# First experts gather their rows of x by token number and normalise them page by page; the router pass scatters 16 bytes per token

## The diff under test

The router pass no longer scatters rows. It keeps, for each token, 16 bytes (the token's number plus one, the inverse deviation, and minus the mean times it) and scatters those to a new DRAM tensor, info, by slot, after that tensor has been cleared. When all have landed, the table is read back in three groups, VectorE turns the numbers into indices, GpSimd gathers the rows of x (f32, 4 KB each) for one page after the other into four buffers, and ScalarE normalises each page into one of two bf16 buffers, which TensorE transposes as before. Slots that no token fills gather row 0. The buffers of the gathered rows take the room that half of the query and key weights had: the query weights are loaded behind gather 32, and the key weights after the experts, in front of the value weights. The ring of normalised blocks in the router pass shrinks from 12 to 4 buffers, and a block waits there for a transpose instead of a scatter.

```diff
 R_XA = 5
-R_XNA = 12
+R_XNA = 4
 U0, U1 = -20, 4 * NBLK + 28
...
     k.mz = sb("meta_zero", [128, 2 * NPAGE], F32)
+    k.info = sb("info_sb", [128, NBLK, 4], F32)
     shared = len(held)
...
     drop(experts)
-    k.xpg = [sb("xpg", [128, 3, DM], BF16), None]
+    k.xg = sb("xg", [128, 4, DM], F32)
+    k.xpg = [sb("xpg", [128, 2, DM], BF16), None]
+    k.it = sb("it", [128, NPAGE, 4], F32)
+    k.ig = sb("ig", [128, NPAGE], U32)
     k.xsT = [sb("xsT", [128, 2, KC, 128], BF16), None]
...
     k.xn3T = sb("xn3T", [128, 2, KC, 128], BF16)
-    k.wqk = sb("wqk", [128, KC, 2 * DM], BF16)
+    k.wkey = sb("wkey", [128, KC, DM], BF16)
+    k.wq = sb("wq", [128, KC, DM], BF16)
     drop(shared)
...
         c = n // NPAGE
-        q.landed(k.s_xpg, n)
+        i = n % NPAGE
+        if c == 0:
+            q.wait_ge(k.s_xs, i + 1)
+            src = k.xpg[0][:, i % 2, :]
+        else:
+            q.landed(k.s_xpg, i)
+            src = k.xpg[1][:, i % 3, :]
         q.wait_ge(k.s_pge, n - 1)
...
             at = 1024 * (6 + n % 2) + 128 * kk
-            m = t.transpose(k.pt[:, at:at + 128], k.xpg[c][:, n % 3, 128 * kk:128 * kk + 128], k.cb[:, 256:384])
+            m = t.transpose(k.pt[:, at:at + 128], src[:, 128 * kk:128 * kk + 128], k.cb[:, 256:384])
         m.then_inc(k.s_pgT, 1)
...
             g, j = which
-            f0 = 2 * (j // 2) + 8 * (j % 2)
+            f0 = 2 * (j // 2)
+            w = k.wkey if j % 2 else k.wq
             for blk in (2 * g, 2 * g + 1):
...
                 for kk in range(KC):
-                    m = t.matmul(bank(k, out, 256 * a, 256), k.wqk[:, kk, 128 * (f0 + a):128 * (f0 + a + 1)],
+                    m = t.matmul(bank(k, out, 256 * a, 256), w[:, kk, 128 * (f0 + a):128 * (f0 + a + 1)],
                                  k.xnT[:, g % 2, kk, :], start=(kk == 0), stop=(kk == KC - 1))
...
+    def row_tokens(g):
+
+        a, b = GROUPS[g]
+        q.landed(k.s_it[g:g + 1], 0)
+        v.tensor_scalar(k.ig[:, a:b], k.it[:, a:b, 0], -1.0, 0.0, op0=ALU.add, op1=ALU.max).then_inc(k.s_ig, 1)
+
     def gated_bias(i):
...
     v.tensor_copy(k.meta[:, :, :], cf(k, "tok"))
+    v.memset(k.info[:, :, :], 0.0)
+    v.drain()
+    v.tensor_copy(k.info[:, :, 0], k.meta[:, :, 0]).then_inc(k.s_mz, 1)
     route_reset()
...
     q.wait_ge(k.s_tab, 1)
+    for g in range(3):
+        row_tokens(g)
     for i in range(NPAGE):
...
         a.drain()
-        a.activation(k.nmi[:, j, 1:2], k.nmi[:, j, 0:1], AF.Copy, bias=0.0, scale=k.inv[:, 0, j, :])
+        a.copy(k.info[:, b, 1:2], k.inv[:, 0, j, :])
+        a.activation(k.info[:, b, 2:3], k.nmi[:, j, 0:1], AF.Copy, bias=0.0, scale=k.inv[:, 0, j, :])
         a.drain()
-        q.landed(k.s_sc[0], b - R_XNA)
-        a.activation(k.xna[:, b % R_XNA, :], k.xa[:, b % R_XA, :], AF.Identity, bias=k.nmi[:, j, 1:2],
+        q.wait_ge(k.s_tp, b - R_XNA + 1)
+        a.activation(k.xna[:, b % R_XNA, :], k.xa[:, b % R_XA, :], AF.Identity, bias=k.info[:, b, 2:3],
                      scale=k.inv[:, 0, j, :]).then_inc(k.s_xn[0], 1)
...
             router_exp(b // 4 - 2)
+    def norm_page(i):
+
+        q.landed(k.s_it[sum(a <= i for a, _ in GROUPS) - 1:][:1], 0)
+        q.landed(k.s_xg, i)
+        q.wait_ge(k.s_pgT, i - 1)
+        a.activation(k.xpg[0][:, i % 2, :], k.xg[:, i % 4, :], AF.Identity, bias=k.it[:, i, 2:3],
+                     scale=k.it[:, i, 1:2]).then_inc(k.s_xs, 1)
+
+    norm_page(0)
+    norm_page(1)
     evict_page(0)
...
             evict_page(i + 1)
+        if i + 2 < NPAGE:
+            norm_page(i + 2)
         store_ys(i)
...
+    def scatter_info(b):
+
+        p.indirect_dma_start(k.info_d, bass.IndirectOffsetOnAxis(k.slot[:, 0, b:b + 1], 0), k.info[:, b, :],
+                             None).then_inc(k.s_sc[0][b % 4], 16)
+
+    def gather_x(i):
+        q.wait_ge(k.s_ig, sum(a <= i for a, _ in GROUPS))
+        q.wait_ge(k.s_xs, i - 3)
+        p.indirect_dma_start(k.xg[:, i % 4, :], None, k.x_d,
+                             bass.IndirectOffsetOnAxis(k.ig[:, i:i + 1], 0)).then_inc(k.s_xg[i % 4], 16)
+
     def gather_ys(b):
...
         q.wait_ge(k.s_rt, m + 1)
+        if m == 0:
+            q.wait_ge(k.s_mz, 2)
+            q.wait_ge(k.s_izo, 32)
         for b in range(BAT * m, BAT * (m + 1)):
-            scatter(0, b, k.xna[:, b % R_XNA, :])
+            q.wait_ge(k.s_xn[0], b + 1)
+            scatter_info(b)
...
     q.wait_ge(k.s_xn[0], NBLK)
-    q.wait_ge(k.s_xl, 24)
-    p.dma_start(k.wqk[:, :, 0:DM], k.wqkv_d[:, :, 0:DM]).then_inc(k.s_wb[0], 16)
-    q.wait_ge(k.s_xl, 44)
-    p.dma_start(k.wqk[:, :, DM:2 * DM], k.wqkv_d[:, :, DM:2 * DM]).then_inc(k.s_wb[1], 16)
+    for i in range(NPAGE):
+        gather_x(i)
+        if i == 32:
+            p.dma_start(k.wq[:, :, :], k.wqkv_d[:, :, 0:DM]).then_inc(k.s_wb[0], 16)
     q.wait_ge(k.s_xl, NPAGE)
...
             if b == 1:
+                p.dma_start(k.wkey[:, :, :], k.wqkv_d[:, :, DM:2 * DM]).then_inc(k.s_wb[1], 16)
                 p.dma_start(k.wv[:, :, :], k.wqkv_d[:, :, 2 * DM:3 * DM]).then_inc(k.s_wb[2], 16)
...
     y.dma_start(k.meta_d.rearrange("(p a) c -> p (a c)", p=128), k.mz[:, :]).then_inc(k.s_mzo, 16)
+    zero = k.info_d.rearrange("(p a) c -> p (a c)", p=128)
+    for half in range(2):
+        y.dma_start(zero[:, 2 * NPAGE * half:2 * NPAGE * (half + 1)], k.mz[:, :]).then_inc(k.s_izo, 16)
     for b in range(NBLK):
...
     q.landed_upto(k.s_sc[0], NBLK)
+    q.wait_ge(k.s_xe, NBLK)
+    for g, (a, b) in enumerate(GROUPS):
+        y.dma_start(k.it[:, a:b, :],
+                    k.info_d[128 * a:128 * b, :].rearrange("(n p) c -> p n c", p=128)).then_inc(k.s_it[g], 16)
     for i in range(NPAGE):
-        page(0, i)
+        q.wait_ge(k.s_xl, i - 2)
         j = i // 3
```

More of the change, by code:

```diff
@@ L167, in build_nc @@
     k.meta_d = nc.dram_tensor("meta", [NPAGE * 128, 2], F32, kind="ExternalOutput").ap()
+    k.info_d = nc.dram_tensor("info", [NPAGE * 128, 4], F32, kind="ExternalOutput").ap()
     k.wkc_d = nc.dram_tensor("wkc", [16, 128, NE * 512], BF16, kind="ExternalOutput").ap()
@@ L302, in build_nc @@
     k.s_xe = sem("xa_T")
-    k.s_sc = [sems("scatterA", R_XNA), sems("scatterC", 8)]
+    k.s_sc = [sems("infoA", 4), sems("scatterC", 8)]
     k.s_xpg = sems("page_in", 3)
+    k.s_xg = sems("rows_gathered", 4)
+    k.s_xs = sem("rows_normed")
+    k.s_it = sems("info_in", 3)
+    k.s_ig = sem("row_tokens")
+    k.s_izo = sem("info_cleared")
     k.s_pgT = sem("page_turned")
@@ L1178, in load_xa, with page @@
         y.dma_start(k.xa[:, b % R_XA, :], k.x_d[128 * b:128 * b + 128, :]).then_inc(k.s_xa[b % R_XA], 16)
[L1180 to L1183, removed]
+    def page(i):
+        q.wait_ge(k.s_pgT, NPAGE + i - 2)
+        y.dma_start(k.xpg[1][:, i % 3, :], k.xs_d[128 * i:128 * i + 128, :]).then_inc(k.s_xpg[i % 3], 16)
     def weights_again(js):
@@ L1249, in sync_program @@
     for i in range(3):
-        page(1, i)
+        page(i)
     q.landed_upto(k.s_x2o, NBLK)
```

## What the kernel has to compute

```python
x = L0_attn_x                      # (32, 2048, 1024) f32, H = 16 heads, window b = 128
# half a mixture of experts, before and after attention: 8 experts, one per token
def ffn(x):
    logits = x @ router_w + router_b
    probs = softmax(logits); gate = max(probs); idx = argmax(probs)
    return gate * (x @ expert_w[idx] + expert_b[idx])
# local attention: blocks of 128 queries see 3 blocks of keys, |i - j| <= 128
def attn(x):
    q, k, v = split_heads(x @ w_qkv)
    p = softmax(mask(q @ k.T * D ** -0.5))
    return merge_heads(p @ v) @ w_proj + b_proj
x = x + 0.5 * ffn(layernorm(x))    # "first experts"
x = x + attn(layernorm(x))
x = x + 0.5 * ffn(layernorm(x))    # "last experts"
```

## Baseline

| what | before |
|---|---|
| time, median of 3 runs | 2633.73 us (2629.69 to 2636.76) |
| profiled execution, its own time | 2645.79 us |
| its span, slowest core (core 3) | 2643.9 us |
| spans of cores 0 to 3, 4 to 7 (medians) | 2631.2 us, 2568.2 us |
| TensorE busy | 2236.2 us (85%) |
| VectorE busy | 1771.0 us (67%) |
| ScalarE busy | 1279.2 us (48%) |
| GpSimd busy | 1128.9 us (43%) |
| DMA, read and written in HBM | 214.08 MB, 125.18 MB |

### One profiled run, no edit

The page is one execution under the profiler, slowest core; times in us unless marked ns, Lnnn a source line. Parts: engine busy times, 40 slices in busy tenths (PEclk is TensorE's granted clock), DMA queues, the critical chain, the costliest instruction groups (busy, mean ns, idle before and its releaser), DMA issues.

```text
span 2643.9 us, 65042 instructions; the slowest of 8 cores (2560.9 to 2643.9 us)
## 1 busy us (share of the span) xinstructions
PE 2236.2 (85%) x20786; PEld 1411.2 (53%) x20786; DVE 1771.0 (67%) x3830; ACT 1279.2 (48%) x3375; POOL 1128.9 (43%) x1514
## 2 busy tenths in 40 slices
PE   1333399996999999999999999999999998479897
PEld 1222254453666666666666666666666665244453
DVE  2666433333688888888878878878778877556665
ACT  3877322221566555555555555555555555112221
POOL 0222200002455555555555455455455555345454
PEclk9999999998999999999999999999999999699999
DMA  7999667846111112112121121112112106477686
GB/s 174 240 257 255 182 228 232 232 159 156 53 34 50 57 42 65 56 43 66 38 61 50 49 66 49 49 49 63 52 50 61 37 30 191 165 204 249 222 258 204
DMA packets 112993, 315.93 MB, mean 119 GB/s; under 512 B 24288, under 2 KB 24672, under 8 KB 105632
## 3 DMA queue, kind: packets, MB, share of 16 engines
q1 hardware_dynamic: 62992, 159.36, 19.8%
q0 software_dynamic: 39456, 133.80, 18.6%
q10 hardware_dynamic: 10224, 18.62, 1.9%
HBM read 214.08 MB, written 125.18 MB: 128 GB/s over the span
## 4 chain that ended last, share of the span: by engine, by line
PE 63%; DMA 9%; DVE 8%; issue 7%; ACT 5%; DVEq 3%; another core or an unknown queue 3%; POOL 1%; ACTq 1%; SPq 0%; POOLq 0%
PE PS L459 15%; PE PS L535 12%; PE PS L548 8%; PE PS L541 7%; PE PS L495 5%; DMA xa<-x 5%; PE PT L510 4%; PE PS L487 4%; PE PS L563 4%; ACT p L985 2%; PE PT L432 2%; DVE nmin L805 2%; DMA xpg<-xs 1%; DMA ysg<-ys,slot 1%
## 5 line engine op out<-in xcount | busy, mean ns | idle before, releaser
L985 ACT ACTIVATE p<-PS,nmin 128x384 bf16<-128x384 f32 (+1 forms) x1024 | 571.6, 564 | 577.9 <-DVE nmin L805 564.0
L1107 POOL TENSOR_SCALAR p<-p,rec 128x384 bf16<-128x384 bf16 (+1 forms) x1024 | 567.1, 569 | 547.4 <-DVE rec L812 545.3
L805 DVE TENSOR_REDUCE nmin<-PS 128x2 f32<-128x768 f32 (+1 forms) x512 | 469.8, 918 | 267.4 <-PE PS L495 237.0
L535 PE MATMUL PS<-xnT,wqk 128*128 128x256 bf16 x4096 | 492.8, 274 | 7.3 <-ACT vtok L995 2.5
L535 PEld LDWEIGHTS PS<-xnT,wqk 128*128 128x128 bf16 x4096 | 392.0, 98 | 53.5 <-issue 9.6
L459 PE MATMUL PS<-wl,xlT 128*128 x1136 | 264.1, 386 | 26.7 <-DVE yo L798 15.8
L548 PE MATMUL PS<-wp,aT 128*128 128x512 bf16 x1024 | 245.5, 383 | 41.1 <-ACT kT L1003 13.0
L832 DVE COPY pT<-PT 128x768 bf16<-128x768 bf16 (+1 forms) x512 | 272.0, 531 | 7.0 <-PE PT L510 3.7
L459 PE MATMUL PS<-wk,xsT 128*128 x1136 | 261.0, 384 | 1.4 <-issue 1.0
L510 PE MATMUL PT<-cb_sb,p 128*128 128x128 bf16 x2944 | 249.2, 220 | 13.7 <-POOL p L1107 13.1
L541 PE MATMUL PS<-wv,xnT 128*128 128x512 bf16 x1024 | 241.8, 379 | 8.5 <-ACT qT L1001 8.2
(11 more groups left out here) (116 smaller groups left out, 3248.5 us busy)
## 6 DMA issues: line engine op xcount, KB each, us to landing
xa<-x SPq DMA_DIRECT2D x64, 512.0 KB
xb<-x SPq DMA_DIRECT2D x64, 512.0 KB, 4.5
xpg<-xs SPq DMA_DIRECT2D x71, 256.0 KB
ys<-yst ACTq DMA_DIRECT2D x71, 256.0 KB, 3.5
xlg<-xs SPq DMA_DIRECT2D x71, 256.0 KB
wk<-ew POOLq DMA_DIRECT2D x16, 1024.0 KB, 13.6
wkc<-wk SPq DMA_DIRECT2D x16, 1024.0 KB, 6.0
x<-x SPq DMA_DIRECT2D x64, 256.0 KB, 4.6
```

The lines of the kernel that those rows point to most:

```text
L535: m = t.matmul(bank(k, out, 256 * a, 256), k.wqk[:, kk, 128 * (f0 + a):128 * (f0 + a + 1)], k.xnT[:, g % 2, kk, :], start=(kk == 0), stop= ...
L805: v.tensor_reduce(k.nmin[:, u % 4, 2 * pair:2 * pair + 2], bass.AP(k.ps, 1024 * pair, [[4096, 128], [512, 2], [1, w]]), axis=AX.X, op=ALU. ...
L985: a.activation(k.p[:, u % 4, w * h:w * (h + 1)], bank(k, h, 0, w), AF.Exp, bias=k.nmin[:, u % 4, h:h + 1], scale=-1.0, accum_out=k.sums[:, ...
L1107: m = p.tensor_scalar(x, x, k.rec[:, u % 4, h:h + 1], 1.0, op0=ALU.mult, op1=ALU.mult)
```

## Measured

Slower: a run takes 2.1% more time than it did.

The changed kernel takes 2697.86 us (median), against 2636.76 us for the kernel before in the runs beside it: a ratio of 1.0212, with a 95% interval from 1.0172 to 1.0253. It is slower by about 56 us. The ratio compares the executions in which no half of the chip ran at a lower clock than the other, three of the five of the changed kernel.

The account below looks back on a forecast made before the run. Transfers were taken to pace the router pass, and ScalarE's in-order work the page loop. Terms of -11 (earlier expert stage), +8 (page loop, net) and +18 us (key weights) gave +15 us, 2649 us, between 2626 and 2674 us.

Parts of the forecast that it names:

- the expert stage starts 11 us earlier: Start of the first expert stage: some 11 us earlier, from 20 us saved in the router pass against about 9 us of hand-over.
- The page loop: First expert stage: ScalarE's in-order work makes the loop over two pages about 0.3 us longer, 10 us in 71 pages.
- The gathers' DMA load: First expert stage: gathering 4 KB instead of 2 KB a row loads the DMA engines, put at 5 us.
- the wait behind a weight load: First expert stage: TensorE's two waits for pages behind the attention weights, 7 us, should go since gathers run further ahead.
- The router pass: Router pass: dropping 16 MB of row scatters returns at most 36.6 us, ScalarE's copies add 12 us; 20 us gain taken.
- The hand-over: Before the first expert page: reading the table back, gathering rows and normalising the page take about 9 us.
- The key weights: Loading after the experts, ahead of the value weights, on the expert-output gathers' queue: third gather about 20 us longer, 18 us net.

## Review

### Why the prediction was wrong, and where it was right

The forecast was 2649 us, 15 us slower, and the measured time is 2697.86 us against 2636.76 us before, a ratio of 1.0212 (1.0172 to 1.0253), some 56 us slower. The direction was right, the size was not. The forecast was a sum of three terms: the expert stage starts 11 us earlier, its page loop costs 8 us net, and the key weights cost 18 us. Measured, as medians of the cores, the stage starts 14.7 us later, is 30.6 us longer, and attention is 10.4 us longer. Two steps failed. The 16-byte scatters had no price, and cost what the row scatters had cost; and the loop over two pages was put too short, 8.1 us instead of 8.5.

The main cause of the loss is the first expert stage, where a normalisation on ScalarE was put into a chain that ScalarE runs in order: the stage went from 288.5 to 319.1 us. Two runs show it from both sides. With the stores issued by SyncE, so that ScalarE no longer waits for the bias to issue them, the changed kernel's stage took 295.3 us, with the same gathers; and the kernel before, with nothing added but one ScalarE operation per page at that place, took 313.3 us.

- **The page loop** was named rightly and sized wrongly. The prediction had ScalarE come 0.3 us late per two pages, 10 us in all, with 5 us for the DMA load and 7 us back from weight loads that no longer delay pages. Measured are 30.6 us, of which the operation alone makes 24.8, that is 24.8 / 71 = 0.35 us per page, or 0.7 us per two. Of the loop's two parts the first, from the bias to the transposes of a later page, was put at 4.2 us or more and took 4.16 us. The second, from those transposes to the next bias of the loop, was put at 3.9 us, the time TensorE took per page; in the trace it takes 4.38 us, 0.44 us to the first matmul and 3.94 us from there to the bias. In the kernel before it took 4.39 us already, so it could have been read there: TensorE started the next page's transposes 0.49 us before that bias, and the page time is shorter by that.
- **The gathers' DMA load** was put at 5 us over the stage. It didn't slow the steady pace: with the stores on SyncE, TensorE was busy for 100.00 of 100 us at a DMA share of 0.83. But the wait behind a weight load, 7 us that were to go, did not go: TensorE waited 16.4 us behind the query weights in that run, and 10.1 us in the changed kernel.
- **The router pass** was to give back 20 us, since 16 MB less is written. It gave 3.2 us, less than this stage differs between runs of the same code (251.2 to 257.5 us), and began 5.3 us later, for which there was no term. That the row scatters cost something was right: with no scatter at all the pass takes 221.9 us, 32.5 us less than before. The step that failed is that small scatters were taken as free: with 16 bytes a token it takes 251.2 us, with 2 KB a token 247.9 us. One kind of scatter was exchanged for another that costs the same. The small ones take 0.4% of the DMA engines' time by their own packets, but a 4 KB packet of the loads of x lasts 280 ns beside them, against 203 ns without. The Trainium skill, "DMA: Bandwidth & Descriptors" (Specifications), gives 512 B as the least transfer for full rate and says that the engine does read-modify-write below it. The traces agree in direction (192 GB/s with the small rows, 225 GB/s with none), but no run here shows the mechanism, and why the packets beside them last longer stays open.
- **The hand-over** was put at 9 us and took 12.6 us: the table's read landed in 3.82 us on the chain, the first gather needed 9.12 us where the page's load had needed 4.21 us.
- **The key weights** ahead of the value weights were put at 18 us. The third gather of the expert outputs took 36.76 us instead of 24.43 us, 12.3 us more, and attention as a whole is 10.4 us longer. No run put the key weights back, so that they make the 10.4 us is argued, not shown.
- **A theory that fell on the way**: that ScalarE's order of eviction and normalisation within a page decides. With the normalisation first the stage took 313.6 us; the transposes no longer waited in the steady pace, but TensorE's own weight loads in front of the pages' matmuls did, 60 times and 24.9 us in all, against 28 times and 11.3 us with the change.

The Trainium skill, "DMA: Bandwidth & Descriptors" (Issuing engines are not separate DMA queues), says that issuing from several engines saves only the sequencer's time, usually small against the transfer. Here moving 71 issues gave 23.8 us in the stage, and 71 issues of 0.34 us are 24 us; but the loop passes one issue per two pages. With the 0.15 us to the next operation, an issue taken out alone would give at most 35 x 0.49 = 17 us, an estimate from the trace. What goes beyond that is the wait for the bias in front of the issue, which held back the two operations behind it; no run takes away one of them alone.

### What to carry to other kernels

Before work is put on an engine that looks half idle, follow its program order: what it waits for in front of the new operation, and who waits behind it, count, not its busy share. A store issued by a compute engine brings its wait into that engine's order; give it to an engine that has nothing else to do. When a loop is added up, read each part from one event to the next in the trace; the time per page is not the time from a page's start to its end. And in this pass bytes saved in a scatter were worth nothing, since as many rows were still scattered: price a scatter by its rows, too, until a trace shows otherwise. A DMA share of 1.0 says nothing on whether the transfers are needed sooner: here it was 0.99 in a pass that, after the first, waited for no load.

### What was not expected of the hardware

- A scatter of 128 x 16 bytes costs a pass that loads x and weights as much as one of 128 x 2 KB: 29.3 and 26.0 us for 64 of them. Both together cost 82.7 us, more than the sum. On cores 0 to 3 alone ScalarE waited 14 times, 93.5 to 101.1 us in all, for a signal that the trace gives to no instruction (waits of the run with both, core 1, 0 to 430 us):

```profile
ACT xnaT L1062 <- remote: 101.1, 14, 7.6
```

  Cores 4 to 7 show no such wait; there VectorE waits for x (core 5, 0 to 430 us):

```profile
DVE mv L636 <- DMA xa<-x: 118.3, 20, 28.0
```

  What holds the signal back stays open.
- Gathers that all read the same row go with slower work beside them: with every page gathered from row 0 the expert stage took 386.8 and 384.8 us in two runs against 319.1 us, and the wait of most time on VectorE was for the stores of the page results (waits of the run without scatters, 300 to 700 us):

```profile
DVE yst L783 <- DMA ys<-yst: 161.1, 37, 7.5
```

  No run tells the one row from what else these two share (pages of zeros, another chip).
- Clearing the 142 KB table in front of the loads of x isn't free either: the two stores landed in 21.1 us beside them, and the first normalised block came 5.3 us later; no run took the clearing away alone.
